# Expert products spread over more slots: up-projection one slot earlier, down-projection one later, three buffers for weighed experts

**Profile.** How to read it: one execution, slowest core, us unless ns; L and a number is a source line. 1 busy time by engine, 2 the same in 40 slices (tenths; PEclk the granted TensorE clock), 3 DMA queues, 4 the chain that set the end, 5 groups by cost and what they waited for, 6 DMA issues and landing times.

```text
span 814.2 us, 11160 instructions
## 1 busy us (share of the span) xinstructions
PE 606.7 (75%) x3082; PEld 342.3 (42%) x3082; DVE 619.7 (76%) x985; ACT 486.1 (60%) x735; POOL 587.5 (72%) x499
## 2 busy tenths in 40 slices
PE   2434614577987899859987898779877986899597
PEld 1212201243554456425643564345534553355255
DVE  5526898678889878888888878888888888786142
ACT  3386659277567855686568746784677564432211
POOL 0104669868987898598968896789778988997122
PEclk9755655889999799999999999999999997799699
DMA  8223224212723263224432363234123324341021
GB/s 339 105 55 129 65 79 155 77 43 93 236 92 98 87 227 109 97 85 130 168 118 66 128 206 97 84 132 129 66 78 128 131 78 124 105 133 54 0 79 45
DMA packets 42887, 90.60 MB, mean 111 GB/s; under 512 B 5568, under 2 KB 28480, under 8 KB 41568
## 3 DMA queue, kind: packets, MB, share of 16 engines
q1 hardware_dynamic: 42848, 90.18, 33.7%
HBM read 85.57 MB, written 3.54 MB: 109 GB/s over the span
## 4 chain that ended last, share of the span: by engine, by line
PE 25%; issue 24%; POOL 21%; DVE 17%; ACT 9%; DMA 2%; SPq 1%; POOLq 1%; DVEq 0%; ACTq 0%
POOL hc L1591 11%; POOL work L1610 4%; PE pf L755 4%; PE pf L529 4%; DVE hs L1248 3%; PE pg L529 3%; PE pf L673 2%; DVE pb L1240 2%; POOL ya L1599 2%; PE pg L641 2%; PE pf L566 2%; DVE stats L1163 2%; DVE pb L1243 1%; ACT xs L862 1%; PE pf L688 1%
## 5 line engine op out<-in xcount | busy, mean ns | idle before, releaser
L1248 DVE TENSOR_TENSOR_SCAN hs<-decay,pb 128x512 f32<-128x512 f32 x192 | 234.4, 1221 | 38.1 <-ACT decay L983 9.1
L1591 POOL TENSOR_TENSOR hc<-hs,cg 128x512 f32<-128x512 f32 x168 | 223.3, 1330 | 51.4 <-DVE hs L1248 48.0
L1599 POOL TENSOR_TENSOR ya<-ya,hc 128x512 f32<-128x512 f32 x144 | 182.8, 1270 | 11.3
L755 PE MATMUL pf<-w,work 128*128 128x192 f32 x576 | 109.8, 334 | 15.3 <-POOL work L1610 14.7
L755 PEld LDWEIGHTS pf<-w,work 128*128 128x128 f32 x576 | 94.5, 191 | 35.3 <-POOL work L1610 32.4
L1610 POOL TENSOR_TENSOR work<-work,cwg 128x512 f32<-128x512 f32 x64 | 81.3, 1270 | 32.5 <-DMA cwg<-cw_home 17.8
L983 ACT ACTIVATE decay<-dt,a_neg 128x504 f32<-128x504 f32 x128 | 90.0, 705 | 19.9 <-DVE hs L1248 10.4
L628 PE MATMUL pb<-bc,sel 96*128 96x512 bf16 x128 | 56.1, 438 | 55.3 <-DVE hs L1248 50.3
L1240 DVE TENSOR_TENSOR pb<-pb,ut 128x512 f32<-128x512 f32 x128 | 87.6, 685 | 10.9 <-PE pb L628 10.7
L1591 POOL TENSOR_TENSOR ya<-hs,cg 128x512 f32<-128x512 f32 x24 | 30.3, 1272 | 62.9 <-DVE hs L1248 45.3
L1023 ACT ACTIVATE work<-pf,half_unscale 128x512 f32<-128x512 f32 x40 | 27.3, 683 | 76.9 <-PE pf L529 76.9
(11 more groups left out here) (207 smaller groups left out, 1204.6 us busy)
## 6 DMA issues: line engine op xcount, KB each, us to landing
cg<-c_home SPq DMA_DIRECT2D x64, 512.0 KB, 3.7
cg<-c_home SPq DMA_DIRECT2D x128, 128.0 KB, 3.9
cwg<-cw_home SPq DMA_DIRECT2D x32, 512.0 KB, 4.3
xs<-in_x_dram SPq DMA_DIRECT2D x8, 1536.0 KB, 7.8
out_dram<-h SPq DMA_DIRECT2D x8, 384.0 KB, 2.6
work<-in_w_dram SPq DMA_DIRECT2D x2, 1152.0 KB, 12.5
w<-in_w_dram SPq DMA_DIRECT2D x1, 864.0 KB, 15.3
cg<-in_in_w_dram SPq DMA_DIRECT2D x1, 704.0 KB, 8.0
```

Source lines behind the costliest of these rows:

```text
L755: last = mm(tok_tile(2, tt), eh[k % 2][:, tt * P:(tt + 1) * P], w2[:, e, :], start=False, stop=(k == EX - 1), skip_group_check=True)
L1248: v.tensor_tensor_scan(hs[u % H_RING], decay[u % A_RING], b[:], 0.0, ALU.mult, ALU.add).then_inc(s_h_ready, 1)
L1591: g.tensor_tensor(dst, hs[u % H_RING], cg[slot][:, j, :], ALU.mult).then_inc(s_hc_ready, 1)
L1599: g.tensor_tensor(ya[:, j, :], ya[:, j, :], hc[j], ALU.add).then_inc(s_y_added, 1)
```

**Old kernel.**

- Time, median of 3: 818.31 us (814.65 to 819.58)
- Profiled execution, its own time: 815.96 us, span 814.2 us
- TensorE busy (weight load): 606.7 us, 75% (342.3 us)
- VectorE busy: 619.7 us, 76%
- ScalarE busy: 486.1 us, 60%
- GpSimd busy: 587.5 us, 72%
- GpSimd waits for statistics (`vare`): 47.2 us in 10 waits, longest 23.9
- `expert_down`, TensorE: 576 matmuls, 109.8 us busy, 15.3 us idle before
- `expert_weigh`, GpSimd: 64 products, 81.3 us busy, 32.5 us idle before

**Computes.**

```
h = tok(x)                                  # clamp, round, 16x16 patches -> (64, 64, 192)
h = h + mixer(layernorm(h))                 # in-projection, conv, scan over 16 states, gate, out-projection
h = h + ffn(layernorm(h))

ffn(x):  w, idx = gate(x)                   # 2 of 8 experts per token, out of 2 of 4 groups
         cw = scatter of w over the 8 experts
         h1, h3 = x @ w1[e].T, x @ w3[e].T  # 192 -> 128, every expert
         y = sum over e of cw[e] * (silu(h1) * h3) @ w2[e].T   # 128 -> 192
         return y + silu(x @ sw1.T) * (x @ sw3.T) @ sw2.T      # shared expert
```

**Modification.** The up-projections and the tanh of an expert move one slot to the front, while VectorE's and GpSimd's products stay where they were (`UP`). The down-projection moves one slot back. The ring of weighed experts `eh` grows from two to three buffers. In the tail the down-projection follows two experts behind the up-projection instead of one.

```diff
 UP = [10] + list(range(12, 12 + E))
-DOWN = [u + 1 for u in UP]
+PE_UP = [9] + list(range(11, 11 + E))
+DOWN = [u + 2 for u in UP]
+EH_RING = 3
...
-        et0, et1, eq, eg0, eg1, eh0, eh1 = (work[:, i, :] for i in range(7))
-        et, eg, eh = (et0, et1), (eg0, eg1), (eh0, eh1)
+        et0, et1, eq, eg0, eg1, eh0, eh1, eh2 = (work[:, i, :] for i in range(8))
+        et, eg, eh = (et0, et1), (eg0, eg1), (eh0, eh1, eh2)
...
-                    last = mm(tok_tile(2, tt), eh[k % 2][:, tt * P:(tt + 1) * P], w2[:, e, :],
+                    last = mm(tok_tile(2, tt), eh[k % EH_RING][:, tt * P:(tt + 1) * P], w2[:, e, :],
...
-                    if post and slot == UP[k]:
+                    if post and slot == PE_UP[k]:
                         expert_up(i - 1, k, pre, not pre)
...
             for k in range(1, EX):
                 expert_up(c, k, False)
-                expert_down(c, k - 1, False)
+                if k >= 2:
+                    expert_down(c, k - 2, False)
+            expert_down(c, EX - 2, False)
             expert_down(c, EX - 1, False)
...
-                    if post and slot == UP[k]:
+                    if post and slot == PE_UP[k]:
                         expert_tanh(i - 1, k)
...
-                if k >= 2:
-                    pool.wait_ge(s_e2_done, c * EX + k - 1)
-                g.tensor_tensor(eh[k % 2], eg[k % 2], cwg[slot][:, j, :], ALU.mult).then_inc(s_eh_ready, 1)
+                if k >= EH_RING:
+                    pool.wait_ge(s_e2_done, c * EX + k - EH_RING + 1)
+                g.tensor_tensor(eh[k % EH_RING], eg[k % 2], cwg[slot][:, j, :], ALU.mult).then_inc(s_eh_ready, 1)
```

**Estimate beforehand.** GpSimd was taken to set the pace in expert slots, with the gain where the stretch ends: 2.2 us for each of six chunks, 13.3 us, plus 1.3 us in the tail, 14.6 us off 818.3, about 804 us (797 to 813).

**Outcome.** The kernel now needs 2.4% less time.

The changed kernel takes 798.03 us (median of 4, 795.44 to 798.58) against 818.56 us (also of 4): a ratio of 0.9764, 95% interval 0.9733 to 0.9796, or about 20 us less. The profiled span went from 814.2 to 795.9 us.

A forecast was written before the change was run, and what follows sets the result against it.

The forecast's parts named there:

- the main wait: End of the expert stretch: GpSimd stands idle 1.77 us for the statistics; predicted to be taken back whole.
- GpSimd's three products set the pace of an expert slot, and nothing is to be had inside: Expert slots: GpSimd's products follow without a gap, 3.81 us per hc; none removed, so nearly nothing gained inside the stretch.
- The wait of 1.77 us for the statistics goes, in six chunks: 10.6 us: End of the stretch: embedding ends over 2 us earlier, so GpSimd's whole 1.77 us wait for the statistics goes.
- It goes partly because the experts' multiplications find their tanh ready: End of the stretch: experts' muls find tanh ready, helping the embedding end over 2 us earlier.
- At the start of the stretch 0.44 us a chunk, 2.7 us in all: Start of the stretch: GpSimd's 0.44 us wait for a scan goes, the scan now standing behind no late mul.
- What follows the statistics shifts along unchanged: Norm, projections and convolution hang on the chain and should shift with it; no gain of their own counted.
- The tail gains 1.3 us: Tail: TensorE's 1.28 us wait for the last weigh before the last down-projection goes, two down-projections standing there: 1.3 us.
- The way to slower: Expert slots: first down-projection delays the spread, GpSimd waits some 1.5 us more per chunk: 828 us; slower by over 1%, 0.05.
- The other half of the danger: End of the stretch, in the slower case of 828 us: ScalarE's softplus holds the chain instead.

**Why the prediction was right, and where it was not.**

The main cause of the gain is the last down-projection's place. In the kernel before it stood in front of the second half of the embedding and held that until GpSimd had weighed the last expert (the weigh is GpSimd's product of an expert's hidden values with their gate weights); the norm's statistics, for which GpSimd waits, hung on the embedding. With that one down-projection moved behind the embedding, and nothing else, the kernel took 806.8 us instead of 818.3; with that one put back in the changed kernel it took 812.8 us instead of 798.0. So 11.5 to 14.7 of the 20 us are its doing, nearly 3 us of them behind the statistics. The forecast of 804 us came to within 6 us of the 798.0 measured, which lies only 1 us above the lower end of the forecast's range (797 to 813): the main wait was found, and a further part of the gain was not.

- *GpSimd's three products set the pace of an expert slot, and nothing is to be had inside.* Right: 3.80 us a slot after the change, 3.81 before.
- *The wait of 1.77 us for the statistics goes, in six chunks: 10.6 us.* Right in place and size: from the last weigh to the statistics it was 6.84 us and is 5.04, 10.6 us over six chunks.
- *It goes partly because the experts' multiplications find their tanh ready.* As a condition this step failed. With the down-projections late, all but the first, and the tanh in its old slot the kernel took 797.8 us, and the statistics came as early (5.02 us behind the last weigh). The earlier tanh does help where only the last down-projection is late: the wait for the statistics, 0.66 us a chunk there, fell to some 0.12 us with it, but the kernel got no faster (806.4 us against 806.8). In the change as a whole the early up-projections pay for another part of it: with all nine down-projections late and no early up-projection the kernel took 817.3 us.
- *At the start of the stretch 0.44 us a chunk, 2.7 us in all.* The size was about right: the stretch from the first weigh to the last shrank by 3.2 us, and 1.3 us were lost ahead of it. The first gap between weighs, 4.2 to 4.5 us in five chunks before, is 3.8 us. The reason given, a scan that stands behind no late multiplication, isn't enough: with the up-projections early and only the last down-projection late, this gap was 4.3 to 4.5 us in all six chunks.
- *What follows the statistics shifts along unchanged.* This step failed, and by it mainly the forecast was 804 us and not 798. From these statistics to those of the next norm it became 4.1 us shorter over the six chunks. GpSimd's product for the scan (`hc`) that had run beside VectorE's addition `dt` took 1.82 us, and takes 1.27 us in five chunks of six. TensorE had waited 1.59 us for it and now waits 0.50 to 0.87 us, and its granted clock was 0.81 in five chunks of six before and 1.00 in all six after. The clock's share can be read where all else is alike: the third chunk took 22.50 us from one statistics to the next at 0.81, and 21.11 us at 1.00 with the last down-projection late alone, where TensorE waited, and the product took, as long as before. That is 1.4 us in the third and likewise in the fifth chunk, 2.8 of the 4.1 us as an estimate. In an even chunk it is worth less: with the up-projections early alone the second chunk took 23.31 us at 0.81 and the fourth 23.10 us at 1.00. The first chunk, whose clock had been full before too, became 0.5 us longer.
- *The tail gains 1.3 us.* Right: from the last statistics to the end it was 54.3 us and is 53.0.
- *The way to slower: the first down-projection with its added tokens meets an up-projection and delays the spread (TensorE's copy of a row of B over the partitions, which VectorE needs for the scan).* This danger is real, though not in the change as a whole. With the down-projections late and the up-projections in their old slots GpSimd waited at the start of every stretch, and 17 us were lost there and just ahead of it. The other half of the danger, a chain held by ScalarE's softplus at the end, didn't come: the statistics came 5.03 us behind the last weigh, as early as in the changed kernel (5.04). Putting only the first down-projection back took the kernel from 817.3 to 797.8 us. In the changed kernel the up-projections run a slot ahead, GpSimd's first operands are there in time, and at most the 1.3 us ahead of the stretch are left of the loss.

The forecast's sum, 14.6 us, falls short of the 18.3 us between the two spans by 3.7, about what the unforeseen part behind the statistics brought. The medians differ by some 2 us more than the profiled spans; no trace tells of that.

One thing stays open. With the up-projections early and the last down-projection late the kernel took 806.4 us, as without the early up-projections (806.8). The 8 us from there to 798 belong to the other eight late down-projections, the third buffer and the tail. The traces spread them over the start of the stretch, the part behind the statistics and the tail (1.3 us). At the start of the stretch the rows show the first down-projection, in its old slot, behind an up-projection that has come to that slot, and VectorE waiting 1.66 us for the spread behind both (0.20 in the changed kernel); no run took these parts from one another.

**What to carry to other kernels.**

In a queue that runs in order, look for the work that stands behind a wait without needing it: here a down-projection that nobody was waiting for held an embedding on which the next norm hung, and moving it by one slot was worth 11.5 us. When a change moves several things, their parts needn't add up (the late down-projections alone brought 1.0 us, the early up-projections alone 3.5, both 20): one part may only pay for the damage of another, and moving a single element of a list can show it. When a chain gets shorter, ask what its operations will run beside at their new times.

**What the runs showed of the hardware.**

GpSimd's product `hc<-hs,cg` of 128x512 took 1.82 us where it started under VectorE's addition `dt<-zt,cvt`, which has two inputs in SBUF, and 1.27 us where it started just behind it; beside `ut<-dt,pf`, whose second input is in PSUM, it was not stretched (1.27 us). The Trainium skill, page "GPSIMD Engine Reference", section "Specifications", says that GpSimd's interfaces to SBUF are shared with VectorE and that VectorE instructions with two SBUF inputs contend for them. The traces agree: the product started 0.69 us before `dt` ended and took 0.55 us more.

TensorE's mean granted clock in the 9.2 us behind the statistics was below 1.00 only where TensorE had waited longest for that product. Over the traces of all eight kernels (before, after and six variants) it waited 1.56 to 1.59 us in 30 such stretches, and the mean granted clock was 0.81 in 11 of them and 1.00 in the others; in the 18 with waits of at most 1.11 us it was 1.00 every time. In the kernel before the granted clock was 0.50 from 416 to 418 us, the lower of the two levels (1.2 and 2.4 GHz), and a matmul of the spread took 0.63 us there instead of 0.38. What decides between the 11 and the other 19 isn't settled.
